# Reordering side work in a masked-attention kernel: new placement tables for scores, exponentials, products, copies and edge tests

### What does this kernel compute?

```python
def reference(x, adj, W, b_W, a_vec, b_a):          # x [8192,128], adj [8192,8192] int32, about 0/1
    h = x @ W.T + b_W
    e = (h @ a1)[:, None] + (h @ a2)[None, :] + b_a[0]
    e = jnp.where(e > 0, e, 0.2 * e)                # leaky relu
    scores = jnp.where(adj > 0, e, NEG_INF)
    attention = softmax(scores, axis=1)
    return layernorm(x + attention @ h, axis=-1)
```

### What was edited?

Five things move; no instruction's arithmetic changes.

- The column scores (64 tiles, all but the first eight by one VectorE instruction each) are spread by two new tables: some between the positive and the negative mask of a pair, the others behind the pair's product and low part. By the end of pair 10's turn, 26 of them are issued where it was 34.
- Product and exponentials of quad 1 come earlier: the exponentials after the first sign tile of pair 1, the product behind pair 0's turn, ahead of the masks of pair 1.
- Products, high copies and low parts have new places; some turns now hold two (products of quads 4 and 5 behind pair 6, 8 and 9 behind pair 14).
- x group 3 is loaded one pair sooner, and groups 5 to 8 later (behind pairs 10, 13, 17 and 22; it was 7, 9, 13 and 17 for groups 5 to 8).
- VectorE alone tests the edges of pairs 0, 1, 13, 25, 26 and 28 (it was 0, 8, 12, 16, 20, 24 and 28); on the others ScalarE takes half.

```diff
-AHEAD = 10
...
-        SCORES_AT = [[] for p in range(PAIRS)]
-        for n, at in enumerate([None, 1, 2, 3, 4, 5, 6, 8, 9]):
-            if n > 0:
-                SCORES_AT[at] += range(QUAD * (n + 1), QUAD * (n + 2))
-        for t in range(5 * GROUP, TILES):
-            SCORES_AT[t // PAIR - AHEAD].append(t)
+        SCORES_WITHIN = [0, 1, 1, 2, 2, 1, 1, 1, 1, 1, 1, 0, 0, 0, 0, 0, 0, 1, 0, 0, 0, 0, 0, 0, 1, 0, 0, 0, 0, 0, 0, 0]
+        SCORES_BEHIND = [0, 3, 3, 1, 2, 0, 3, 2, 0, 0, 0, 2, 4, 4, 3, 0, 4, 0, 0, 4, 0, 3, 3, 0, 1, 0, 0, 0, 0, 0, 0, 0]
+        scores_from = [GROUP + sum(SCORES_WITHIN[:p]) + sum(SCORES_BEHIND[:p]) for p in range(PAIRS)]
...
-        X_AFTER = {1: 2, 3: 3, 5: 4, 7: 5}
-        X_AFTER.update({(r - 1) * PPG - AHEAD - 1: r for r in range(6, GROUPS + 1)})
-
-        PRODUCT_AT = {1: 1, 3: 2, 4: 3, 6: 4, 7: 5}
-        PRODUCT_AT.update({2 * q - 4: q for q in range(6, QUADS)})
-
-        HIGH_AT = {2: 1, 4: 2, 5: 3, 7: 4, 8: 5}
-        HIGH_AT.update({2 * q - 2: q for q in range(6, QUADS)})
-
-        LOW_AT = {2: 1, 4: 2}
-        LOW_AT.update({2 * q - 1: q for q in range(3, QUADS)})
-
-        FACTORS_AT = {1: 1, 3: 2, 5: 3, 7: 4}
-        FACTORS_AT.update({(r - 1) * PPG - 5: r for r in range(5, GROUPS + 1)})
+        X_AFTER = {1: 2, 2: 3, 5: 4, 10: 5, 13: 6, 17: 7, 22: 8}
+
+        PRODUCTS_AT = {3: [2], 4: [3], 6: [4, 5], 8: [6], 10: [7], 14: [8, 9], 17: [10], 18: [11], 21: [12, 13], 25: [14, 15]}
+
+        HIGHS_AT = {2: [1], 4: [2], 6: [3], 8: [4], 10: [5], 12: [6], 13: [7], 16: [8, 9], 19: [10], 20: [11], 23: [12, 13], 28: [14, 15]}
+
+        LOWS_AT = {2: [1], 4: [2], 6: [3], 8: [4], 9: [5], 12: [6, 7], 16: [8, 9], 18: [10], 20: [11], 23: [12], 25: [13], 27: [14], 29: [15]}
+
+        FACTORS_AT = {3: [2], 6: [3], 9: [4], 14: [5], 18: [6], 21: [7], 26: [8]}
 
         def on_scalar(p):
 
-            if p < EARLY_PAIRS:
-                return p > 0
-            return p % 4 > 0
+            return p not in (0, 1, 13, 25, 26, 28)
...
                 if p >= 1:
                     signs(p, 0)
+                if p == 1:
+                    column_factors(1)
                 signs(p, 1)
...
                     positive(p, whole).then_inc(pos_done, 1)
                     if EARLY_PAIRS <= p < PAIRS - 1:
                         edges(p + 1)
+                    column_scores(range(scores_from[p], scores_from[p] + SCORES_WITHIN[p]))
                     dve.wait_ge(pos_done, p + 1)
                     negative(p, whole).then_inc(neg_done, 1)
-                if p in LOW_AT:
-                    low_parts(LOW_AT[p])
-                if p in PRODUCT_AT:
-                    product(PRODUCT_AT[p])
-                column_scores(SCORES_AT[p])
+                for q in LOWS_AT.get(p, []):
+                    low_parts(q)
+                for q in PRODUCTS_AT.get(p, []):
+                    product(q)
+                column_scores(range(scores_from[p] + SCORES_WITHIN[p], scores_from[p] + SCORES_WITHIN[p] + SCORES_BEHIND[p]))
                 if p < EARLY_PAIRS:
                     edges(p + 1)
-                if p == PPG + 3:
+                if p == 0:
+                    product(1)
+                if p == 7:
                     row_factors()
```

More of the change, by code:

```diff
@@ L413, in _ @@
                     shared_edges(p)
[L414 to L418, removed]
+                for r in FACTORS_AT.get(p, []):
+                    column_factors(r)
+                for q in HIGHS_AT.get(p, []):
+                    high_parts(q)
+                if p == 26:
                     act.wait_ge(u_arg, 2)
```

### Where does the old version spend its time?

How to read it: one execution, slowest core, us unless ns; L and a number is a source line. 1 busy time by engine, 2 the same in 40 slices (tenths; PEclk the granted TensorE clock), 3 DMA queues, 4 the chain that set the end, 5 groups by cost and what they waited for, 6 DMA issues and landing times.

```text
span 150.0 us, 4188 instructions; the slowest of 8 cores (147.7 to 150.0 us)
## 1 busy us (share of the span) xinstructions
PE 135.6 (90%) x1609; PEld 123.8 (83%) x1609; DVE 134.7 (90%) x368; ACT 125.8 (84%) x167; POOL 9.1 (6%) x25
## 2 busy tenths in 40 slices
PE   4994999989999599999999999999999999999830
PEld 1883899978889489899999999999999999999720
DVE  4669899799999999999999999999999986799981
ACT  3479879598977999988997999999999999447760
POOL 2000102002020002000200020004000000000000
PEclk9997589999999999999999999999999999999995
DMA  6799999999999999999999999999999600000111
GB/s 86 209 317 327 323 313 330 326 323 304 348 323 333 341 334 311 327 349 334 323 332 353 334 343 337 341 343 347 316 340 339 258 26 0 0 7 18 45 42 37
DMA packets 7507, 38.76 MB, mean 258 GB/s; under 512 B 832, under 2 KB 2112, under 8 KB 3520
## 3 DMA queue, kind: packets, MB, share of 16 engines
q1 hardware_dynamic: 7488, 38.51, 78.0%
HBM read 37.98 MB, written 0.52 MB: 257 GB/s over the span
## 4 chain that ended last, share of the span: by engine, by line
PE 48%; DMA 26%; DVE 18%; issue 4%; SPq 1%; ACT 1%; DVEq 0%; ACTq 0%
DMA adj_ring<-adj_t 26%; PE psum L538 25%; PE psum L536 23%; DVE high L856 2%; DVE masks L743 2%; DVE y L877 2%; DVE edge L738 2%; DVE num L863 2%; DVE stats L882 1%; DVE parts L706 1%; DVE masks L748 1%; DVE scrap L657 1%; DVE prod L683 1%; SPq L274 1%; DVE mv L892 1%
## 5 line engine op out<-in xcount | busy, mean ns | idle before, releaser
L536 PE MATMUL psum<-parts,masks 128*128 128x258 f16 x512 | 120.5, 276 | 5.5 <-DVE masks L748 4.8
L538 PE MATMUL psum<-parts,masks 128*128 128x129 f16 x1024 | 120.6, 224 | 0.0
L538 PEld LDWEIGHTS psum<-parts,masks 128*128 128x128 fp8e4 x1024 | 101.1, 99 | 7.4
L368 ACT ACTIVATE sign<-s_row,s_neg 128x1024 int8<-128x1024 f32 x63 | 68.5, 1135 | 0.0
L536 PEld LDWEIGHTS psum<-parts,masks 128*128 128x128 fp8e4 x512 | 51.0, 100 | 7.3 <-DVE masks L748 4.1
L386 ACT ACTIVATE edge<-adj_ring 128x1024 int8<-128x1024 int32 x25 | 26.1, 1043 | 5.3 <-DMA adj_ring<-adj_t 5.3
L738 DVE TENSOR_SCALAR edge<-adj_ring 128x1024 uint8<-128x1024 int32 (+1 forms) x31 | 24.5, 790 | 1.2 <-DMA adj_ring<-adj_t 1.0
L743 DVE SCALAR_TENSOR_TENSOR masks<-edge,sign 128x512 uint32<-128x512 uint32 (+1 forms) x33 | 22.2, 673 | 3.3 <-ACT edge L386 2.3
L748 DVE SCALAR_TENSOR_TENSOR masks<-edge,masks 128x512 uint32<-128x512 uint32 (+1 forms) x33 | 22.1, 669 | 0.3
L683 DVE TENSOR_TENSOR prod<-x_all,vk 128x1032 f32<-128x1032 f32 (+1 forms) x17 | 19.7, 1162 | 0.1
L706 DVE SCALAR_TENSOR_TENSOR parts<-prod,parts 128x1032 f16<-128x1032 f32 (+1 forms) x17 | 19.8, 1162 | 0.0
(11 more groups left out here) (84 smaller groups left out, 65.7 us busy)
## 6 DMA issues: line engine op xcount, KB each, us to landing
adj_ring<-adj_t SPq DMA_DIRECT2D x31, 1024.0 KB, 25.8
x_all<-x_groups SPq DMA_DIRECT2D x7, 516.0 KB, 27.4
adj_ring<-adj_t SPq DMA_DIRECT2D x2, 512.0 KB, 8.8
x_all<-x_groups SPq DMA_DIRECT2D x2, 258.0 KB, 4.5
out<-o SPq DMA_DIRECT2D x8, 64.0 KB, 1.6
par<-params SPq DMA_DIRECT2D x1, 128.0 KB, 23.0
par<-params SPq DMA_DIRECT2D x1, 66.0 KB, 2.4
```

The lines of the kernel that those rows point to most:

```text
L368: nc.scalar.activation(sign[:, p % SIGN_RING, k * R:(k + 1) * R], s1_row[:], ACT.Sign, bias=s2_neg[:, t:t + 1], scale=-1.0).then_inc(sign_ ...
L536: nc.tensor.matmul(acc_pos(b), mask(0), part(0, 0, PARTS), start=(t == 0), stop=(t == TILES - 1), skip_group_check=True)
L538: last = nc.tensor.matmul(acc_neg(b), mask(1), part(1, lo, lo + DA), start=False, stop=(t == TILES - 1 and lo > 0), skip_group_check=True)
```

### What were the times without the change?

| | |
|---|---|
| median of 3 runs | 151.79 us (151.31 to 152.14) |
| time of the profiled execution | 151.75 us |
| its span, slowest core (core 7) | 150.0 us (fastest core 147.7) |
| TensorE busy | 135.6 us (90%) |
| VectorE busy | 134.7 us (90%) |
| ScalarE busy | 125.8 us (84%) |
| mean granted TensorE clock, core 7 | 0.966 |

### Faster or slower?

The changed kernel took 149.92 us (median of 10 runs, 149.23 to 159.36), the kernel before 151.79 us (median of 10 runs, 151.23 to 152.41). The mean of the eight cores' spans over the runs fell from 148.9 to 147.2 us. One run of the changed kernel, that of 159.36 us, was slow, with a granted clock of 0.88 to 0.90 on four cores, and is left out of the ratio and of the mean span.

What follows compares the result with a forecast made beforehand. TensorE was taken to hardly idle from pair 9's start, so only earlier waits could shrink; pair 9 starting at 54.25 instead of 54.69 us gave a sum of 0.4 us, hence 151.3 us, range 150.2 to 152.4.

Steps and rivals of the forecast that it cites:

- TensorE hardly idles behind pair 9's start: TensorE from pair 9's start at 54.69 us: hardly idles again, so the change can only act on waits before it.
- the waits that the profile shows as all there was to gain, 3.4 us: TensorE's waits up to pair 9, 5.4 us in sum, without the untouched 2.04 us before the first masked matmul.
- the scores taken out of turns 8 to 10 are worth nothing: VectorE, first eleven turns: eight scores fewer, 1.7 us, mostly behind pair 8, where TensorE was said not to wait any more.
- Pair 7 was forecast 0.6 us later, held up by two products: TensorE at pair 7: two products behind pair 6 hold its start at about 45.7 us.
- pair 8 was forecast 0.3 us sooner: TensorE at pair 8: waits for its own low part and starts at about 50.4 instead of 50.67 us.
- pair 4 was forecast 0.8 us later: TensorE at pair 4: starts at 33.5 instead of 32.73 us; pair 3's block lands later, two scores between that pair's masks.
- The forecast way to the other side: ScalarE's late copies of quads 5, 7 and 10 stall VectorE; pairs 12 to 20 over 1 us late, time 152.8 us.

### Why was the prediction wrong?

The measured gain of 1.9 us (149.92 against 151.79) has two causes. Between pairs 4 and 12 TensorE lost 1.36 us less (31.79 instead of 33.15 us, mean of the cores), because VectorE's turns got shorter and, at the same time, the adjacency blocks of pairs 8 to 11 landed 1.4 to 3.5 us sooner. And the end of the program became 0.65 us shorter (7.46 instead of 8.11 us from the last scaling), because SyncE's program is one instruction shorter and a piece of code is no longer fetched in the midst of the last store. The start of pair 4, 0.34 us later, and 0.15 us behind pair 12 go against this; the sum is the 1.51 us that the profiled executions differ in. Told in the prediction's order: it had TensorE 0.3 us ahead at pair 8 and 0.44 us at pair 9, and nothing behind; the traces have 0.44 us at pair 8, a further 0.57 us before pairs 9 to 11 and 0.65 us at the end, less 0.15 us in between.

**That TensorE hardly idles behind pair 9's start was the step that failed first.** The prediction took the waits that the profile shows as all there was to gain, 3.4 us, and put pair 9 at 3.85 us behind pair 8, which is the old distance of 4.02 us less the wait shown, 0.19 us, as if that were TensorE's own time for a pair. It is 3.66 us, as the spacing from pair 12 on shows. On core 7 the waits shown before pairs 5 to 11 sum to 2.8 us, the spacings above 3.66 to 4.1 us: each shown wait falls 0.16 to 0.18 us short of what it cost, and pairs 10 and 11 lost 0.15 and 0.25 us with no wait shown at all. By this the saving ended at pair 9 with 0.4 us, where it went on.

**That the scores taken out of turns 8 to 10 are worth nothing was wrong for the same reason.** In the kernel before VectorE needed 3.80 to 3.91 us per turn there, more than TensorE's 3.66, and the pairs came at VectorE's pace. The changed kernel lost nothing before pairs 9 to 11, where 0.57 us were lost. Putting the scores back in these turns, on top of the old order of the x loads, made the loss there grow from 0.29 to 0.91 us, and the mean span by 0.41 us. (Of the 0.29 us, 0.20 came from one core whose granted clock fell to 0.50 for 3.4 us.)

**The turns up to pair 8 came out about right, in part by luck.** Pair 7 was forecast 0.6 us later, held up by two products, and came 0.48 us later as a mean; pair 8 was forecast 0.3 us sooner and came 0.44 us sooner. But pair 4 was forecast 0.8 us later, and was 0.34 us later, though its cause was sized well (pair 3's block was to land 1.5 us later and landed 1.55 us later), so that from pair 4 to pair 8 the change saved 0.78 us and not the 1.0 us forecast. And for pair 8 the prediction counted one score and one low part less, and not that ScalarE now tests half of that pair's edges. With pair 8's edges put back on VectorE alone, the loss before it grew from 1.00 to 1.51 us, so this is 0.5 us of the 0.93 us gained there. With the scores of turns 1 to 7 moved out from between the masks, pair 4 to pair 12 took 0.54 us more. The first score between two masks costs half of its 0.21 us, since VectorE stands there for 0.11 us anyway; the prediction charged the whole.

**The later x loads were given no term.** The prediction counted that x group 3 is loaded sooner, and not that groups 5 to 8 are loaded later. With the x loads alone back in their old places the kernel took 151.07 us, and pair 4 to pair 12 took 1.16 us more (0.90 us on the seven cores whose clock didn't fall): the test of pair 9's edges then waited 1.02 us for its block on core 0, ahead of pair 8's mask. In the kernel before this wait wasn't to be seen, as the block of pair 9 had landed 1.4 us and that of pair 10 0.6 us ahead of its test, as a mean of the cores. I had looked whether VectorE waits for blocks and not how soon it would, once it is faster. The two causes aren't to be added. Less work without sooner blocks is worth little: with the x loads in their old places pair 4 to pair 12 took 32.95 us, where the kernel before took 33.15, and the mean span over ten runs was 0.63 us shorter, no more than the end gives by itself. Both together give 1.36 us. Sooner blocks without less work weren't run; in the kernel before VectorE waited for a block of pairs 8 to 11 on one core alone, for 0.13 us, so by its trace there was next to nothing for them to gain alone.

**The end of the program was given no term, and it changed.** ScalarE no longer tests pair 1's edges, so SyncE's wait for that test is gone from its program. In the kernel before, an 8 KB piece of code is fetched 0.60 to 0.88 us behind the issue of the last 64 KB store, while its packets run; in the changed kernel it comes 1.37 us or more behind it, when they are through. The store of core 1 landed in 3.0 us before and in 1.6 us after. One superfluous wait put into SyncE's program of the changed kernel, on a second chip, brought the fetch back to 0.60 to 0.96 us, that store to 3.4 us and the end to 8.32 us; in the kernel before, the same wait taken out with pair 1's edges gave 1.5 us and 7.39 us, on that second chip too. In the traces with the early fetch, sixteen cores in all, the last packets of the store, eight or more, start only when the fetch has ended, and the very last starts 0.18 to 0.25 us behind that end, whether the fetch took 0.3 or 1.9 us. So some of the store's packets stood behind the fetch.

According to the Trainium skill (Runtime: NRT & Kernel Launch, "Instruction fetch mechanics") a sequencer fetches its next page of code by a DMA queue of its own while it executes the current one. The traces show such pieces, of 8,192 bytes, on queue 14 while the program runs; that this one belongs to SyncE is shown by the added wait alone. The Trainium skill (DMA: Bandwidth & Descriptors, "Queues, rings and completion order") says that a DMA engine alternates between its queues packet by packet; the trace agrees as far as the store's packets wait for the one piece of 8 KB and then run on.

**The forecast way to the other side came in part, and cost little.** ScalarE's late copies were to hold VectorE up until pairs 12 to 20 come over 1 us late. On all eight cores VectorE did wait for the copy of quad 10, one of those named, for 0.27 to 0.85 us. But it was far enough ahead of TensorE: the pairs from 12 to 28 lost 0.20 us as a mean of the cores, 0.15 of it at pair 19 on two cores (0.90 and 0.29 us there). On the core with 0.90 us VectorE had also waited 0.86 and 0.37 us for two blocks by then.

What stays open: whether making quad 1's exponentials and product early gained anything. It wasn't run alone. The traces show no gain: pair 2 starts at 23.54 us before and 23.41 us after as a mean, and on three cores there is a new wait of about 1.5 us for pair 1's mask. Nor was the rest of the gain at pair 8, some 0.4 us beside the edge test, split between scores and the low part. The profiled spans differ by 1.5 us and the means over all runs by 1.7; the remaining 0.2 us has no place in the traces.

### What carries over to other kernels?

Measure what a stage loses by the spacing of its steps against the spacing where it runs freely, not by the waits that a profile lists; here a VectorE that was 4% too slow (3.80 against 3.66 us) showed no wait at all. When a producer gets faster, look for what stands right behind its present pace (here blocks that had landed 1.4 and 0.6 us ahead of use), and move both at once. And when a change adds or drops an instruction on a queue's engine, compare the end of the program too, before the time is put down to the work that was moved.

### What did the runs show of the hardware that was not expected?

- One wait more or less in SyncE's program moved the landing of the last 64 KB store between 1.6 us and 1.8 to 3.4 us, on all eight cores and two chips, through the place of an 8 KB code fetch. With the early fetch the store's very last packet started 0.18 to 0.25 us behind the fetch's end on all sixteen cores.
- A wait of TensorE costs more than is shown: shown waits of 0.25, 0.28 and 0.32 us before pairs 5, 6 and 7 stood for 0.41, 0.45 and 0.49 us of spacing.
- With the old x loads TensorE waited 1.95 us before pair 8 on one core, and 1.2 us later the granted clock fell to 0.50, the 1.2 GHz level, for 3.4 us; pair 9 came 1.60 us late. On another core of the same execution a wait of 2.00 us was not followed by a fall.
- The kernel before took 151.77 us on one chip and 152.90 us on another.
